# Patch embedding of a vision tower: neighbours read as offset views of pixel rows of 15 with a zero column, instead of from shifted copies

## The reference, cut to the stage that is changed

The image is 14 x 14 patches of 16 x 16 pixels in 3 channels. A token is 64 features of its own patch, and 16 features of each of four windows that are moved by half a patch. A moved window covers half of the own patch and half of a neighbour's, with zeros outside the image.

## Time and profile before

| | |
|---|---|
| time, median of 2 runs | 714.93 us (713.03 to 716.82) |
| the profiled execution | 716.88 us; span of its slowest core 715.1 us, of the eight 702.6 to 715.1 us |
| TensorE / VectorE / ScalarE / GpSimd busy | 80% / 81% / 60% / 54% of the span |
| granted TensorE clock, cores | 0.865 to 0.922 |
| the token stage | from the start to about 107.5 us, 15% of the span |

### The profile page before, as it was taken

The page is one execution under the profiler, slowest core; times in us unless marked ns, Lnnn a source line. Parts: engine busy times, 40 slices in busy tenths (PEclk is TensorE's granted clock), DMA queues, the critical chain, the costliest instruction groups (busy, mean ns, idle before and its releaser), DMA issues. The chain is left out here.

```text
span 715.1 us, 7474 instructions; the slowest of 8 cores (702.6 to 715.1 us)
## 1 busy us (share of the span) xinstructions
PE 573.1 (80%) x2181; PEld 371.1 (52%) x2181; DVE 580.3 (81%) x805; ACT 425.7 (60%) x748; POOL 385.9 (54%) x271
## 2 busy tenths in 40 slices
PE   5759974778988869977869977969666998989856
PEld 5748742334544535534435534534233777879754
DVE  6998336999898899799899799897997777889512
ACT  4224555674773765874776874775734767756603
POOL 2544137459459559759569759559534434333001
PEclk9878885878877998999999999999999998868876
DMA  8510233051041041051051051052000850000031
GB/s 241 197 62 1 69 113 121 2 140 42 22 121 40 18 122 44 1 137 45 4 134 45 2 137 46 2 136 59 0 1 0 275 196 1 0 1 1 0 90 45
DMA packets 13414, 48.54 MB, mean 68 GB/s; under 512 B 1638, under 2 KB 5163, under 8 KB 12478
## 3 DMA queue, kind: packets, MB, share of 16 engines
q1 hardware_dynamic: 12238, 47.29, 22.6%
q10 hardware_dynamic: 1136, 0.79, 0.4%
HBM read 46.01 MB, written 2.06 MB: 67 GB/s over the span
## 5 line engine op out<-in xcount | busy, mean ns | idle before, releaser
L1593 POOL TENSOR_TENSOR mb_rings<-scan 128x788 f32<-128x788 f32 x128 | 227.7, 1795 | 85.0 <-DVE mb_rings L1678 76.7
L1277 PE MATMUL mb_ps<-mb_rings,ident 128*128 128x394 f32 x512 | 220.0, 557 | 1.3 <-DVE mb_rings L1689 1.3
L1678 DVE TENSOR_TENSOR_SCAN mb_rings<-mb_ps,mb_rings 128x788 f32<-128x788 f32 x106 | 189.9, 1792 | 24.1 <-ACT mb_ps L1422 13.5
L1422 ACT ACTIVATE mb_ps<-scan,neg_a 128x394 f32<-128x394 f32 x212 | 118.1, 584 | 112.9 <-DVE mb_rings L1678 100.5
L1277 PEld LDWEIGHTS mb_ps<-mb_rings,ident 128*128 128x128 f32 x512 | 108.4, 217 | 57.8 <-issue 29.9
L1689 DVE TENSOR_TENSOR mb_rings<-mb_rings,mb_ps 128x788 f32<-128x788 f32 x128 | 121.5, 949 | 6.8 <-PE mb_ps L1264 5.2
L1264 PE MATMUL mb_ps<-mb_bc,sel 96*128 96x394 bf16 x128 | 47.6, 372 | 84.8 <-DVE mb_rings L1689 81.7
L1264 PEld LDWEIGHTS mb_ps<-mb_bc,sel 96*128 96x128 bf16 x128 | 12.6, 99 | 146.4 <-DVE mb_rings L1689 129.1
L1087 POOL TENSOR_TENSOR ex_gl<-mb_rings,ex_gh 128x394 fp32r<-128x394 f32 x31 | 35.1, 1131 | 61.8 <-ACT ex_gh L1081 61.8
L1678 DVE TENSOR_TENSOR_SCAN mb_rings<-scan,mb_rings 128x788 f32<-128x788 f32 x22 | 51.2, 2328 | 0.0
L420 POOL TENSOR_TENSOR scan<-scan 128x788 f32<-128x788 f32 x8 | 14.9, 1860 | 62.4 <-ACT scan L395 62.4
(11 more groups left out here) (308 smaller groups left out, 1209.6 us busy)
## 6 DMA issues: line engine op xcount, KB each, us to landing
scan<-b_rows SPq DMA_DIRECT2D x32, 788.0 KB, 6.9
scan<-in_modes_w SPq DMA_DIRECT2D x4, 2048.0 KB
tk_pix<-in_pixels SPq DMA_DIRECT2D x4, 1176.0 KB, 9.8
mw<-in_moe_w SPq DMA_DIRECT2D x2, 1024.0 KB
scan<-in_tok_w SPq DMA_DIRECT2D x3, 384.0 KB, 6.2
mw<-in_taps SPq DMA_DIRECT2D x1, 1024.0 KB
out<-fi_res SPq DMA_DIRECT2D x4, 197.0 KB, 2.7
by_mode<-mx_rows SPq DMA_DIRECT2D x2, 256.0 KB, 2.3
```

The lines of the kernel that those rows point to most:

```text
L1277: mm = nc.tensor.matmul(y_ps[:, half, 0:T], S.ident[:], hc[:, k % RING, half], start=False, stop=(k == NS - 1))
L1422: return nc.scalar.activation(out, dt[:, d, half], ACT.Exp, scale=S.neg_a[:, d, half, k:k + 1])
L1593: nc.gpsimd.tensor_tensor(db[:, k % RING], dtx[:, d], bs[:, k].unsqueeze(1).to_broadcast([P, 2, T]), ALU.mult).then_inc(s.db.sem, 1)
L1678: nc.vector.tensor_tensor_scan(hst[:, k % RING].rearrange("q h t -> q (h t)"), decays.place(S, (n, d, k)), db[:, k % RING].rearrange("q h ...
```

```diff
+SIDE = 8
+TILES = 2 * CH + SIDE
+PARTS = (0, CH, CH + SIDE, TILES)
@@ tokens
+    LOWER = (2, 3, 5)
+    STRIDE = GRID + 1
+    ROWED = PAIR * GRID * STRIDE + 2
-        wh, wl = sb("wh", [P, 3 * CH, D], F32R), sb("wl", [P, 3 * CH, D], F32R)
+        wh, wl = sb("wh", [P, TILES, D], F32R), sb("wl", [P, TILES, D], F32R)
-        ph, pl, sh, sl = (sb(x, [P, CH, TP], F32R) for x in ("ph", "pl", "sh", "sl"))
+        ph, pl = (sb(x, [P, CH, ROWED], F32R) for x in ("ph", "pl"))
+        def patches(x, by=0):
+
+            at = 1 + by
+            return x[:, at:at + PAIR * GRID * STRIDE].rearrange("q (r j) -> q r j", j=STRIDE)[:, :, 0:GRID]
+        CONV_FRONT = ((0, 2), (1, 4))
@@ TensorE
-            for k in range(3 * CH):
+            for k in range(TILES):
...
             def chunk(n, p, c):
...
-                three(acc, c, ph[:, c], pl[:, c], first=(c == 0))
-
-                a, b = (0, GRID) if c % 2 == 0 else (GRID, 0)
-                three(images(acc)[:, :, a:a + ROWS], 2 * CH + c, images(ph[:, c])[:, :, b:b + ROWS],
-                      images(pl[:, c])[:, :, b:b + ROWS])
-                pe.wait_ge(s.shifted.sem, s.shifted.at(n, 4 * (c + 1)))
-                three(acc, CH + c, sh[:, c], sl[:, c], last=(c == CH - 1)).then_inc(s.tok.sem, 1)
+                three(acc, c, c, patches, first=(c == 0))
+
+                a, b = (1, 0) if c in LOWER else (0, 1)
+                three(by_image(acc)[:, :, a:a + GRID - 1], CH + SIDE + c, c,
+                      lambda x: by_image(patches(x))[:, :, b:b + GRID - 1])
+                sides = ((c, c % 2),) if c < 4 else ((2 * c - 4, 0), (2 * c - 3, 1))
+                for k, right in sides:
+                    mm = three(acc, CH + k, c, lambda x: patches(x, -1 if right else 1), last=(k == SIDE - 1))
+                mm.then_inc(s.tok.sem, 1)
...
-                if (n, c) == (0, 5):
+                if (n, c) == CONV_FRONT[0]:
...
+                elif (n, c) == (0, 5):
+                    M.project_pe(pe, 0, 0, 7)
                 elif (n, c) == (1, 1):
-                    M.project_pe(pe, 0, 0, 7)
-                elif (n, c) == (1, 3):
                     M.project_pe(pe, 0, 0, 8)
-                elif (n, c) == (2, 2):
+                elif (n, c) == CONV_FRONT[1]:
@@ ScalarE
-                        act.wait_ge(s.shifted.sem, s.shifted.at(n + 2, 4 * (c + 1)))
-                        nc.scalar.activation(ph[:, c], pix[:, 1 - p, c], ACT.Copy).then_inc(s.high.sem, 1)
+                        nc.scalar.activation(patches(ph[:, c]), dense(pix[:, 1 - p, c]), ACT.Copy).then_inc(s.high.sem, 1)
...
-                    if (n, c) == (0, 5):
+                    if (n, c) == (0, 3):
@@ GpSimd
-                        pool.wait_ge(s.shifted.sem, s.shifted.at(n + 2, 4 * (c + 1)))
-                        nc.gpsimd.tensor_tensor(pl[:, c], pix[:, 1 - p, c], ph[:, c], ALU.subtract)\
+                        nc.gpsimd.tensor_tensor(patches(pl[:, c]), dense(pix[:, 1 - p, c]), patches(ph[:, c]),
+                                                ALU.subtract)\
@@ VectorE
-            def shift(n, c):
-
-                dve.wait_ge(s.high.sem, s.high.at(n, c + 1))
-                dve.wait_ge(s.tok.sem, s.tok.at(n - 1, c + 1))
-                for src, dst, ready in ((ph, sh, s.high), (pl, sl, s.low)):
-                    dve.wait_ge(ready.sem, ready.at(n, c + 1))
-                    a = src[:, c].rearrange("q (r j) -> q r j", j=GRID)
-                    b = dst[:, c].rearrange("q (r j) -> q r j", j=GRID)
-                    nc.vector.tensor_copy(b[0:64, :, 0:GRID - 1], a[0:64, :, 1:GRID]).then_inc(s.shifted.sem, 1)
-                    nc.vector.tensor_copy(b[64:P, :, 1:GRID], a[64:P, :, 0:GRID - 1]).then_inc(s.shifted.sem, 1)
...
                 for c in range(CH):
-                    if live(3):
-                        shift(n + 3, c)
@@ laid_out
+    here, side, above = chunks(w.transpose(2, 3, 4, 5, 6, 0, 1).reshape(3, 2, 2, 64, 3, D)).reshape(CH, P, 3, D)\
+        .transpose(2, 0, 1, 3)
+    mixed = [x for both in side[4:] for x in (np.concatenate([both[:64], np.zeros_like(both[64:])]),
+                                              np.concatenate([np.zeros_like(both[:64]), both[64:]]))]
+    m["tok_w"] = np.concatenate([here, side[:4], mixed, above]).transpose(2, 0, 1)
```

More of the change, by code:

```diff
@@ L467, in tokens @@
     G = S.G
-    ROWS = NPATCH - GRID
+    LOWER = (2, 3, 5)
+    STRIDE = GRID + 1
+    ROWED = PAIR * GRID * STRIDE + 2
     with ExitStack() as ctx:
@@ L474, in tokens @@
         work = S.scan[:, AREAS["da"][0]:AREAS["da"][0] + 6 * T]
-        w_nat = work[:, 0:3 * CH * D].rearrange("q (k d) -> q k d", d=D)
+        w_nat = S.scan[:, AREAS["da"][0]:AREAS["da"][0] + TILES * D].rearrange("q (k d) -> q k d", d=D)
         sq, rec, nrm = (work[:, x * 2 * T:(x + 1) * 2 * T].rearrange("q (p t) -> q p t", p=2) for x in range(3))
-        wh, wl = sb("wh", [P, 3 * CH, D], F32R), sb("wl", [P, 3 * CH, D], F32R)
+        wh, wl = sb("wh", [P, TILES, D], F32R), sb("wl", [P, TILES, D], F32R)
         pix = sb("pix", [P, 2, CH, TP])
-        ph, pl, sh, sl = (sb(x, [P, CH, TP], F32R) for x in ("ph", "pl", "sh", "sl"))
+        ph, pl = (sb(x, [P, CH, ROWED], F32R) for x in ("ph", "pl"))
         tok_ps, var_ps, cen_ps = (ctx.enter_context(nc.psum_tensor(f"tk_{x}", [P, 2, 512], F32))
@@ L485, in tokens @@
         w2 = S.mw2[:, 8 * D:(8 + FF) * D]
-        sel = S.scan[0:96, AREAS["da"][0] + 6 * T:AREAS["da"][0] + 6 * T + 2 * NS]
+        sel = S.scan[0:96, AREAS["da"][0] + TILES * D:AREAS["da"][0] + TILES * D + 2 * NS]
         fold_ps = M.conv_ps
@@ L492, in tokens @@
         late_load = ctx.enter_context(nc.semaphore("tk_late_load"))
-        zeros = ctx.enter_context(nc.semaphore("tk_zeros"))
         bias_pe = ctx.enter_context(nc.semaphore("tk_bias_pe"))
@@ L502, in tokens @@
         wlow = ctx.enter_context(nc.semaphore("tk_wlow"))
-        cleared = ctx.enter_context(nc.semaphore("tk_cleared"))
-        s = S.tk = signals(S.ctx, nc, "tk", high=CH, low=CH, shifted=4 * CH, tok=CH, sq=1, var=1, log=1, rec=1, nrm=1, h=1,
+        gaps_cleared = ctx.enter_context(nc.semaphore("tk_gaps_cleared"))
+        s = S.tk = signals(S.ctx, nc, "tk", high=CH, low=CH, tok=CH, sq=1, var=1, log=1, rec=1, nrm=1, h=1,
                     cen=1, sq2=1, var2=1, log2=1, rec2=1, x=1)
@@ L508, in tokens, with dense, by_image @@
         block = ctx.enter_context(nc.Block())
+        def patches(x, by=0):
+            at = 1 + by
+            return x[:, at:at + PAIR * GRID * STRIDE].rearrange("q (r j) -> q r j", j=STRIDE)[:, :, 0:GRID]
+        def dense(x):
+            return x.rearrange("q (r j) -> q r j", j=GRID)
+        def by_image(x):
+            return x.rearrange("q (b r) j -> q b r j", b=PAIR)
         def bank_of(k):
@@ L524, in _ @@
             for part in range(3):
-                at = slice(part * CH, (part + 1) * CH)
+                at = slice(*PARTS[part:part + 2])
                 sp.dma_start(w_nat[:, at], I.tok_w[:, at]).then_inc(w_part[part], 16)
@@ L533, in _ @@
                     sp.wait_ge(s.low.sem, s.low.at(2 * i + p - 2))
-                    if i == 0 and p == 1:
-                        sp.wait_ge(cleared, 4)
                     sp.dma_start(pix[:, p].rearrange("q c t -> q (c t)"),
@@ L547, in _ @@
                 .then_inc(bias_pe, 1)
-            for k in range(3 * CH):
-                if k % CH == 0:
-                    pe.wait_ge(w_part[k // CH], 16)
+            for k in range(TILES):
+                if k in PARTS:
+                    pe.wait_ge(w_part[PARTS.index(k)], 16)
                 if k >= 6:
@@ L553, in _ @@
                 nc.tensor.matmul(bank_of(k), w_nat[:, k], S.center[:], start=True, stop=True).then_inc(wfold_pe, 1)
-            pe.wait_ge(wlow, 3 * CH)
+            pe.wait_ge(wlow, TILES)
+            pe.wait_ge(gaps_cleared, 2)
             def fold():
@@ L567, in fold, with three @@
                 mm.then_inc(folded_pe, 1)
-            def three(out, k, high, low, first=False, last=False):
+            def three(out, k, c, at, first=False, last=False):
+                high, low = (at(x[:, c]) for x in (ph, pl))
                 nc.tensor.matmul(out, wh[:, k], high, start=first, stop=False, skip_group_check=True)
@@ L574, in chunk @@
             def chunk(n, p, c):
-                acc = tok_ps[:, p, 0:TP]
+                acc = dense(tok_ps[:, p, 0:TP])
                 if c == 0:
@@ L666, in step @@
                         M.silus(act, (0, 0))
-                    elif (n, c) == (1, 2):
+                    elif (n, c) == (1, 0):
                         M.project_act(act, 0, 0, 8)
                         M.project_act(act, 0, 0, 12)
-                    elif (n, c) == (1, 3):
+                    elif (n, c) == (1, 2):
                         for k in (9, 10, 11):
@@ L723, in _ @@
             nc.vector.memset(M.xflip[:], 0.0).then_inc(flip_cleared, 1)
[L724 to L730, removed]
+            dve.wait_ge(flip_cleared, 1)
```

(29 more changed lines are left out.)

## The result

The changed kernel takes 697.91 us (median of 11 runs, 695.45 to 698.48) against 717.44 us for the kernel before (10 runs beside it): the ratio is 0.9737, 95% interval 0.9712 to 0.9761. Some runs of these kernels are some per cent longer at a lower granted clock on one die or both, and every median and ratio from here on leaves them out. In the two profiles the span of the slowest core goes from 715.1 to 696.7 us, 18.4 us, and the median of the eight spans from 706.0 to 695.0 us, 11.0 us: of the kernel before, the two slowest cores had a granted clock of 0.865 and 0.869, the others 0.881 to 0.922.

What follows compares the result with a forecast made beforehand. VectorE bounds the token stage, then TensorE: from 16 us, products 10 and 40, two convolutions at 6.6, folding to variances 13, tail 6, ending near 98 instead of 107.5 us. The 9.5 us saved give 705 us, range 697 to 713.

Steps and rivals of the forecast that it cites:

- VectorE limits the token stage, and TensorE becomes the limit without the copies: Token stage, 19 to 76 us: VectorE busy 5.6 of every 6 us; dropping 53 us of its work makes TensorE the limit.
- VectorE is late with the normalization, and TensorE waits 5.72 us for it: Token stage, group 0: the normalization stands behind the copies in VectorE's list, so TensorE idles 5.72 us for h.
- Some 30 products at half clock, 10 us: Token stage, from about 16 us: some 30 of TensorE's 240 products run at half clock, taking 10 us.
- 240 products, 50 us in all: Token stage, TensorE: some 30 products at half clock, 10 us, and the rest at 0.18 to 0.20 us, 40 us.
- Two convolutions at 6.6 us each: Token stage: the sum for TensorE counts two convolutions of 6.6 us each.
- Folding, projections, means and tail, 19 us: Token stage: folding, projections, means and variances 13 us; the tail from the last product to X, 6 us.
- The layout costs 5.5 us and the reads moved by one element are free: Token stage, TensorE: 24 more products add 4.6 us, two more weight tiles about 0.9 us; the odd offset is free.
- The earlier convolution and its chain fit under the products: Token stage: the convolution starts earlier, and its chain of ScalarE and GpSimd work fits under the products; no size given.
- The gain of the stage goes through to the end: After the token stage: scans begin only when the block ends, so 9.5 us reach the end, apart from a little clock loss.
- TensorE reads short runs at half rate, about 748 us: Rival, token stage: 240 products cost 0.18 us more each, 43 us, so about 748 us; slower by over 2% got 6%.

## Why the time came into the range, and which terms of the sum missed

The forecast was 705 us, 697 to 713 us, by way of a token stage that ends near 98 us instead of 107.5. The time was 697.91 us, 0.9 us above the low edge. Faster by over 2% had been given a chance of 19%, and it is what happened: the ratio is 0.9737 (0.9712 to 0.9761). That the time came into the range is partly luck. The forecast gain was 9.9 us, from 714.93 us, and the measured one is 19.5 us, from 717.44 us; the same ratio on 714.93 us gives 696.1 us, below the range. The mechanism was right and the size was not: the terms for TensorE's work were priced at the low clock of the kernel before.

**The main cause is that VectorE no longer makes the moved copies, and above all that they no longer stand ahead of the normalizations in its list.** Taking the copies out of the kernel before, with layout, products and places as they were and the neighbours at the sides left out of the result, moved the start of the first scan from 107.5 to 89.6 us (medians of the eight cores), 17.9 us, and the time to 0.9704 (0.9636 to 0.9772) of before. Putting 96 copies of the same size back on VectorE in the changed kernel, whose results nobody reads or waits for, moved it from 95.1 to 112.7 us, 17.6 us, and the time back to 1.0007 (0.997 to 1.0044) of before. As many copies put behind the normalizations, except for eight chunks' worth ahead of the first and five ahead of the last, cost 4.2 us in the stage. The order in the list was varied only in the changed kernel, with its places; how the 17.9 us of the kernel before divide between TensorE's waits for a chunk's copies and its waits for the normalization was not tried.

**The three parts of the change, in the stage:** 17.9 us gained by the copies that went, 2.5 us lost by the layout (92.1 us for it without copies at the old places, against 89.6 us for the old layout without copies), 3.0 us lost by the new places (95.1 against 92.1 us). That is 12.4 us net, as the medians of before and after show. The three are steps of one way from before to after; each was measured with one setting of the others, and another order would divide the 12.4 us otherwise. On the slowest core the gain in the stage was 16.0 us: before, that core ran at a granted clock of 0.82 from 60 to 80 us, where core 5 had 1.00, and its first scan started at 111.0 us, that of core 5 at 106.1.

Step by step:

- *VectorE limits the token stage, and TensorE becomes the limit without the copies.* Held. Between 16 and 80 us of the changed kernel TensorE is busy 63.7 of 64 us at a granted clock of 1.00, VectorE 11.1 us.
- *VectorE is late with the normalization, and TensorE waits 5.72 us for it.* Held, but it was taken for one item beside the waits for each chunk. It can hold the whole loss alone: with copies that nobody reads or waits for, TensorE waits 10.20 us for the same h, and the gain is gone. By the trace of the kernel before, TensorE was idle 6.3 us for copies and 6.1 us for h; what hangs on a late h, the convolution and the low clock, comes on top.
- *Some 30 products at half clock, 10 us.* Missed. From the first product on, at 16.3 us, they follow each other every 0.19 us. Before, the profiled core had a granted clock of 0.50 from 16 to 22 us, its lower level of 1.2 GHz, between waits for the copies of the first chunks, and nine more products ran at that level behind the wait of 5.72 us. After, TensorE goes from product to product there and runs at 1.00, 2.4 GHz, and the wait is gone. The estimate took the old clock along. What sets the clock was not tried by itself; another core (core 1) had 0.97 over the first 20 us before, with the same kernel, where the profiled one had 0.89.
- *240 products, 50 us in all.* Missed for that reason: 168 at 0.19 and 72 at 0.177 us are 44.7 us, 5.3 us less.
- *Two convolutions at 6.6 us each.* Missed: that is their length at a clock of 0.81. In the changed kernel, at 1.00, it is 5.0 us from the start of one to the next product, so 3.2 us less for both.
- *Folding, projections, means and tail, 19 us.* About right: the work other than products and convolutions up to the last product is 10.7 us, and the last X comes 9.4 us after that, 20.1 us in all. From the first product at 16.3 us these terms together (44.7, 10.0 and 20.1) give 91.1 us, where the last X ends on the slowest core, in place of 98.
- *The layout costs 5.5 us and the reads moved by one element are free.* Half right. The 392-column products follow each other every 0.19 us, where the old layout has 0.18 at the same clock; the last product starts 5.6 us later for the layout as a whole. Only 2.5 us of that reach the first scan: with the old layout TensorE waits 1.3 us longer for ScalarE, and behind that wait the granted clock is 0.58 from 74 to 78 us, where the new layout has 1.00, and the second convolution takes 6.68 us instead of 5.46.
- *The earlier convolution and its chain fit under the products.* They do, but it was work that fitted elsewhere already: at the old place the second convolution runs while the last group is normalized. The move cost 3.0 us in the stage.
- *The gain of the stage goes through to the end.* Held in the main: on the slowest cores 16.0 us, then 604.1 us before and 601.7 us after from the first scan to the end; by the medians of the eight cores 12.4 us, then 598.6 and 600.2 us. Neither difference behind the scan was tried; the clock of the slowest core between 150 and 200 us was 0.79 before and 0.93 after.
- *TensorE reads short runs at half rate, about 748 us.* Did not happen: 0.19 against 0.18 us for a product.

The Trainium skill, page "PSUM — Partial Sum Buffer", section "Engine vs sequencer instructions", says that the queues of ScalarE, VectorE and GpSimd are strict FIFO. The trace agrees: with copies that nobody reads put back, the normalization, whose last input from ScalarE was ready at 35.4 us, stood until 48.7 us behind copies that had nothing to do with it, and ran at 34.8 us without them.

## What to carry to other kernels

An engine that feeds several consumers in program order costs more than its busy time says. Look for the short operation on the path that stands behind long ones off the path; moving most of the copies behind it took their price in the stage from 17.6 to 4.2 us. When a sum is made for a kernel with fewer waits, take the prices of its instructions from stretches without waits: prices from stretches at a low clock carry the old problem into the forecast. And when a bottleneck goes, test again the order that was made around it: here the earlier places cost 3.0 us in the stage against the old ones; in the time of the whole kernel the two can't be told apart.

## What the runs showed of the hardware

- A copy on VectorE of 64 x 364 elements, SBUF to SBUF, takes 0.34 us alone and 1.0 to 1.1 us when it starts during a subtraction of GpSimd of 0.96 us. VectorE's timeline in the kernel with dead copies at their old place:

```profile
22.80 0.34 DVE L770 CAST tk_sh<-tk_wh 64x364 fp32r<-64x364 f32 x1
23.17 1.00 DVE L771 CAST tk_sh<-tk_wh 64x364 fp32r<-64x364 f32 x1
24.20 0.34 DVE L770 CAST tk_sl<-tk_wh 64x364 fp32r<-64x364 f32 x1
24.57 1.10 DVE L771 CAST tk_sl<-tk_wh 64x364 fp32r<-64x364 f32 x1
```

  GpSimd's timeline of the same kernel and stretch:

```profile
22.83 1.14 POOL L716 TENSOR_TENSOR tk_pl<-tk_pix,tk_ph 128x392 fp32r<-128x392 f32 x1 [0.27 <-ACT tk_ph L677]
24.51 0.96 POOL L716 TENSOR_TENSOR tk_pl<-tk_pix,tk_ph 128x392 fp32r<-128x392 f32 x1 [0.54 <-ACT tk_ph L677]
```

  The copy that starts during the subtraction pays for most of it, and the next runs at full speed; where a subtraction starts just behind a copy (22.83 us), it takes 1.14 us. Both long copies end 0.20 us after the subtraction, though one began 0.80 us and the other 0.90 us before its end. The Trainium skill, page "SBUF — State Buffer", section "Who interferes with whom", calls the port pair that the two share an exclusive lock. These rows agree in the main: the long copy ends when the subtraction is through and is not slowed by a factor, but 0.20 us is less than the 0.34 us of a copy alone, so a part of it fell into the subtraction. Four copies of 0.34 us would be 1.4 us a chunk; in the kernel before they took 2.2 us.
- Moving reads of TensorE in fp32r as 28 runs of 14 elements with a gap, at an odd offset too, cost 0.19 us a product against 0.18 us for 392 elements in one run, both at a granted clock of 1.00. The reads began at elements 0, 1 and 2 of a row, without a difference.
- ScalarE writes the same gapped layout at the price of the dense one (530 ns both). GpSimd's subtraction, its output and one input gapped, takes 960 ns; with both dense, in the kernel without copies, it takes 1037 ns. Why it is faster was not tried.
- All eight cores together kept a granted clock of 0.97 to 1.00 from 16 to 80 us with TensorE busy 63.4 to 64.0 of 64 us. The Trainium skill, page "TensorE: Matmul & The Clock Gate", section "Seeing it yourself", says to budget 1.95 GHz for sustained dense matmuls on all cores. In this stretch the measured clock was higher (0.97 to 1.00 of 2.4 GHz); later in the same run it was lower, 0.81 between 100 and 120 us on core 0.
